# A two-layer graph network with residual norms: fewer dummy products, x in five transfers, and a last chunk closed tile by tile

### What is the reference?

```python
def _L0_gnn_ref(x, A, W1, b1, W2, b2):
    h = relu(A @ (x @ W1) + b1)
    return relu(A @ (h @ W2) + b2)

def _L1_gnn_ref(x, A, W1, W2, W3):
    A2 = A @ A
    A3 = A2 @ A
    return (A @ x @ W1 + A2 @ x @ W2 + A3 @ x @ W3) / 3.0

x = _layernorm(x + _L0_gnn_ref(x, adj, ...))
x = _layernorm(x + _L1_gnn_ref(x, adj, ...))
```

### What does the change do?

Seven dummy products run instead of twelve. x comes in five transfers instead of four: W1 with tiles 0 and 1 on ScalarE's queue, and tiles 2 and 3, 4 to 7, 8 to 11 and 12 to 15 on SyncE's queue. The third group of x is split after the first tile of hop 0 and not before it. The last chunk is closed in three pieces (tiles 0 and 1, tile 2, tile 3): the products that bring the residual into the three banks all stand ahead of the products that turn the tiles; statistics, moments and variance follow piece by piece; ScalarE scales and stores piece 0, VectorE scales pieces 1 and 2, which SyncE stores.

```diff
-X_SPLIT = (0, 0, 0, 3)
-WARM = 12
+X_SPLIT = (0, 0, 1, 3)
+
+LEAD = 2
+WARM = 7
...
+PIECES = (slice(0, 2), slice(2, 3), slice(3, 4))
...
+        def piece_bank(piece):
+
+            if piece == 2:
+                return pair[:, 0, 0:D].rearrange("p (t d) -> p t d", d=D)
+            return weighted[:, 0:half_tiles, :] if piece == 0 else turned[:, 0:1, :]
+
+        def last_tiles(piece):
+
+            return slice(TILES - TPC + PIECES[piece].start, TILES - TPC + PIECES[piece].stop)
...
-            for g in range(1, len(X_GROUPS)):
-                part = slice(1 + X_GROUPS[g][0], 1 + X_GROUPS[g][1])
+            for g, (first, last) in enumerate(X_GROUPS):
+                part = slice(1 + (first or LEAD), 1 + last)
                 sp.dma_start(lead[:, part, :], lead_in[:, part, :]).then_inc(lead_sems[g], 16)
...
+            for piece in range(1, len(PIECES)):
+                tiles = last_tiles(piece)
+                sp.wait_ge(last_normalised, piece)
+                sp.dma_start(out_rows[:, tiles, :], nodes[:, tiles, :]).then_inc(out_stored, 16)
...
+            pool.wait_ge(normalised, whole_groups * TPC)
+            for piece, part in enumerate(PIECES):
+                pool.wait_ge(variance_ready, whole_groups * HALVES + piece + 1)
+                nc.gpsimd.tensor_tensor(rstd[:, part], variance[:, part], exponent[:, part], ALU.pow
+                                        ).then_inc(rstd_ready, 1)
...
             def first_products(g):
 
-                pe.wait_ge(lead_sems[g], 16)
                 first, last = X_GROUPS[g]
                 for t in range(first, last):
+                    if t == 0:
+                        pe.wait_ge(lead_first, 16)
+                    if t == (first or LEAD):
+                        pe.wait_ge(lead_sems[g], 16)
...
-            for half in range(HALVES):
-                bank = last_banks[half]
-                tiles = last_hop_groups[CHUNKS - 1 + half]
-                nc.tensor.matmul(bank[:, 0:half_tiles, :], ident[:], nodes[:, tiles, :], start=True, stop=False)
-                pe.wait_ge(chunk_evacuated, HOPS * CHUNKS + half)
-                for t in range(half_tiles):
-                    k = half * half_tiles + t
-                    last = nc.tensor.matmul(bank[:, t, :], chunk_t[:, k * P:(k + 1) * P], ident[:],
-                                            start=False, stop=(t == half_tiles - 1))
+            for piece in range(len(PIECES)):
+                nc.tensor.matmul(piece_bank(piece), ident[:], nodes[:, last_tiles(piece), :], start=True, stop=False)
+            for piece, part in enumerate(PIECES):
+                pe.wait_ge(chunk_evacuated, HOPS * CHUNKS + part.start // half_tiles)
+                for t in range(part.start, part.stop):
+                    last = nc.tensor.matmul(piece_bank(piece)[:, t - part.start, :], chunk_t[:, t * P:(t + 1) * P],
+                                            ident[:], start=False, stop=(t == part.stop - 1))
                 last.then_inc(post_multiplied, 1)
...
-            first = slice(0, 1 + X_GROUPS[0][1])
-            act.dma_start(lead[:, first, :], lead_in[:, first, :]).then_inc(lead_sems[0], 16)
+            first = slice(0, 1 + LEAD)
+            act.dma_start(lead[:, first, :], lead_in[:, first, :]).then_inc(lead_first, 16)
...
+            act.wait_ge(shift_ready, whole_groups * HALVES + 1)
+            for t in range(half_tiles):
+                nc.scalar.activation(nodes[:, TILES - TPC + t, :], weighted[:, t, :], ACT.Identity, bias=shift[:, t:t + 1],
+                                     scale=rstd[:, t:t + 1]).then_inc(normalised, 1)
+            tiles = last_tiles(0)
+            act.wait_ge(normalised, whole_groups * TPC + half_tiles)
+            act.dma_start(out_rows[:, tiles, :], nodes[:, tiles, :]).then_inc(out_stored, 16)
...
-            for half in range(HALVES):
-                dve.wait_ge(post_multiplied, HOPS * CHUNKS + half)
-                norm_stats(hop, c, half, last_banks[half])
-                norm_moments(hop, c, half)
-            for half in range(HALVES):
-                first = c * TPC + half * half_tiles
-                dve.wait_ge(rstd_ready, half_of(hop, c, half) + 1)
-                for t in range(half_tiles):
-                    at = half * half_tiles + t
-                    last = nc.vector.tensor_scalar(nodes[:, first + t, :], last_banks[half][:, t, :],
-                                                   moments[:, at, 0:1], rstd[:, at:at + 1], ALU.subtract, ALU.mult)
-                last.then_inc(last_normalised, 1)
+
+            done = HOPS * CHUNKS - 1
+            for piece, part in enumerate(PIECES):
+                m = whole_groups * HALVES + piece
+                dve.wait_ge(post_multiplied, done + piece + 1)
+                for t in range(part.start, part.stop):
+                    last = nc.vector.bn_stats(stats[:, t, :], piece_bank(piece)[:, t - part.start, :])
+                last.then_inc(stats_ready, 1)
+
+                dve.wait_ge(shift_ready, whole_groups * HALVES)
+                dve.wait_ge(stats_ready, m + 1)
+                for t in range(part.start, part.stop):
+                    last = nc.vector.bn_aggr(moments[:, t, :], stats[:, t, :])
+                last.then_inc(moments_ready, 1)
+                dve.wait_ge(moments_ready, m + 1)
+                nc.vector.tensor_scalar(variance[:, part], moments[:, part, 1], EPS, None, ALU.add
+                                        ).then_inc(variance_ready, 1)
+            norm_shift(HOPS - 1, CHUNKS - 1, 0)
+            for piece in range(1, len(PIECES)):
+                t = PIECES[piece].start
+                dve.wait_ge(rstd_ready, whole_groups * HALVES + piece + 1)
+                nc.vector.tensor_scalar(nodes[:, TILES - TPC + t, :], piece_bank(piece)[:, 0, :], moments[:, t, 0:1],
+                                        rstd[:, t:t + 1], ALU.subtract, ALU.mult).then_inc(last_normalised, 1)
```

More of the change, by code:

```diff
@@ L174, in graph_layers @@
         resident_in = [[sem(f"resident_in{c}_{j}") for j in range(GROUPS)] for c in range(CHUNKS)]
+        lead_first = sem("lead_first")
         lead_sems = [sem(f"lead_in{g}") for g in range(len(X_GROUPS))]
@@ L210, in graph_layers @@
         half_tiles = TPC // HALVES
-        last_hop_groups = [slice(c * TPC, (c + 1) * TPC) for c in range(CHUNKS - 1)]
-        last_hop_groups += [slice(t, t + half_tiles) for t in range(TILES - TPC, TILES, half_tiles)]
-        last_banks = [weighted, turned]
         halves = [slice(h * half_tiles, (h + 1) * half_tiles) for h in range(HALVES)]
@@ L275, in _ @@
             sp.dma_start(par[:, V3:], params[:, V3:]).then_inc(layer_1_in, 16)
[L276 to L280, removed]
-                sp.dma_start(out_rows[:, tiles, :], nodes[:, tiles, :]).then_inc(out_stored, 16)
-            sp.wait_ge(out_stored, 16 * len(last_hop_groups))
+            for c in range(CHUNKS - 1):
+                tiles = slice(c * TPC, (c + 1) * TPC)
+                sp.wait_ge(normalised, (CHUNKS + c + 1) * TPC)
+                sp.dma_start(out_rows[:, tiles, :], nodes[:, tiles, :]).then_inc(out_stored, 16)
+            for piece in range(1, len(PIECES)):
+                tiles = last_tiles(piece)
+                sp.wait_ge(last_normalised, piece)
+                sp.dma_start(out_rows[:, tiles, :], nodes[:, tiles, :]).then_inc(out_stored, 16)
+            sp.wait_ge(out_stored, 16 * (CHUNKS - 1 + len(PIECES)))
         @block.gpsimd
@@ L291, in _ @@
             pool.wait_ge(exponent_ready, 1)
-            for m in range((whole_groups + 1) * HALVES):
+            for m in range(whole_groups * HALVES):
                 n, half = m // HALVES, m % HALVES
@@ L612, in _ @@
                 visits(n)
-            hop, c = HOPS - 1, CHUNKS - 1
-            for half in range(HALVES):
-                dve.wait_ge(post_multiplied, HOPS * CHUNKS + half)
-                norm_stats(hop, c, half, last_banks[half])
-                norm_moments(hop, c, half)
-            for half in range(HALVES):
-                first = c * TPC + half * half_tiles
-                dve.wait_ge(rstd_ready, half_of(hop, c, half) + 1)
-                for t in range(half_tiles):
-                    at = half * half_tiles + t
-                    last = nc.vector.tensor_scalar(nodes[:, first + t, :], last_banks[half][:, t, :],
-                                                   moments[:, at, 0:1], rstd[:, at:at + 1], ALU.subtract, ALU.mult)
-                last.then_inc(last_normalised, 1)
+            done = HOPS * CHUNKS - 1
[19 more added lines that the diff above has]
+                                        rstd[:, t:t + 1], ALU.subtract, ALU.mult).then_inc(last_normalised, 1)
 def kernel(x, adj, L0_gnn_W1, L0_gnn_b1, L0_gnn_W2, L0_gnn_b2, L1_gnn_W1, L1_gnn_W2, L1_gnn_W3):
```

### What did one profiled run look like?

The page is one execution under the profiler, slowest core; times in us unless marked ns, Lnnn a source line. Parts: engine busy times, 40 slices in busy tenths (PEclk is TensorE's granted clock), DMA queues, the critical chain, the costliest instruction groups (busy, mean ns, idle before and its releaser), DMA issues.

```text
span 255.6 us, 3768 instructions
## 1 busy us (share of the span) xinstructions
PE 248.9 (97%) x1160; PEld 206.6 (81%) x1160; DVE 200.7 (79%) x391; ACT 191.2 (75%) x335; POOL 16.3 (6%) x23
## 2 busy tenths in 40 slices
PE   8999999999999999999999999999999999999992
PEld 8878888888888888877888888888888888888871
DVE  0699898896878999898877777777676767889854
ACT  2699888887768878879687877867686867687850
POOL 1000000000003030230000000000000000203032
PEclk9999999999999999999999999999999999999997
DMA  7999999920000000000000000000000000010101
GB/s 228 360 389 385 386 385 388 397 95 0 0 3 1 1 0 3 0 0 1 3 1 0 0 0 3 0 0 1 4 0 0 0 3 0 0 42 3 42 27 56
DMA packets 11108, 20.49 MB, mean 80 GB/s; under 512 B 1232, under 2 KB 1872, under 8 KB 10960
## 3 DMA queue, kind: packets, MB, share of 16 engines
q1 hardware_dynamic: 10944, 19.93, 21.5%
q10 hardware_dynamic: 144, 0.33, 0.4%
HBM read 19.20 MB, written 1.05 MB: 79 GB/s over the span
## 4 chain that ended last, share of the span: by engine, by line
PE 92%; DVE 4%; ACT 2%; issue 1%; POOLq 0%; DVEq 0%; ACTq 0%
PE filters L369 19%; PE filters L362 19%; PE filters L363 19%; PE pair L369 9%; PE pair L362 9%; PE pair L363 9%; PE weighted L337 3%; PE filters L378 2%; PE turned L339 2%; DVE ring_low L603 2%; ACT ring_high L495 1%; PE pair L310 1%; DVE operand_low L562 1%; DVE stats L524 0%; PE turned L310 0%
## 5 line engine op out<-in xcount | busy, mean ns | idle before, releaser
L603 DVE TENSOR_TENSOR ring_low<-adj,ring_high 128x512 fp32r<-128x512 f32 x240 | 159.6, 687 | 34.2 <-ACT ring_high L495 31.5
L495 ACT ACTIVATE ring_high<-adj 128x512 fp32r<-128x512 f32 x240 | 148.3, 628 | 31.2 <-PE filters L363 17.7
L362 PE MATMUL filters<-ring_high,operand_low 128*128 128x512 f32 x156 | 62.0, 397 | 0.4 <-ACT ring_high L495 0.4
L369 PE MATMUL filters<-ring_low,operand_high 128*128 128x512 f32 x156 | 61.0, 391 | 0.0
L363 PE MATMUL filters<-ring_high,operand_high 128*128 128x512 f32 x156 | 60.8, 389 | 0.0
L369 PEld LDWEIGHTS filters<-ring_low,operand_high 128*128 128x128 f32 x156 | 29.3, 188 | 6.7 <-DVE ring_low L603 0.4
L362 PEld LDWEIGHTS filters<-ring_high,operand_low 128*128 128x128 f32 x156 | 29.3, 188 | 6.1 <-issue 0.6
L363 PEld LDWEIGHTS filters<-ring_high,operand_high 128*128 128x128 f32 x156 | 29.3, 188 | 5.7
L362 PE MATMUL pair<-ring_high,operand_low 128*128 128x512 f32 x84 | 33.3, 396 | 0.0
L369 PE MATMUL pair<-ring_low,operand_high 128*128 128x512 f32 x84 | 33.0, 393 | 0.2
L363 PE MATMUL pair<-ring_high,operand_high 128*128 128x512 f32 x84 | 32.7, 390 | 0.0
(11 more groups left out here) (75 smaller groups left out, 210.4 us busy)
## 6 DMA issues: line engine op xcount, KB each, us to landing
adj<-a_t SPq DMA_DIRECT2D x48, 256.0 KB, 9.7
resident_raw<-a_t SPq DMA_DIRECT2D x16, 256.0 KB, 9.7
nodes<-x_rows SPq DMA_DIRECT2D x1, 1024.0 KB, 12.0
lead<-lead_in SPq DMA_DIRECT2D x3, 256.0 KB, 4.0
out_rows<-nodes SPq DMA_DIRECT2D x3, 256.0 KB, 2.4
lead<-lead_in ACTq DMA_DIRECT2D x1, 320.0 KB, 3.9
out_rows<-nodes SPq DMA_DIRECT2D x2, 128.0 KB, 1.9
lift_raw<-lifts SPq DMA_DIRECT2D x1, 128.0 KB, 11.8
```

Of the source, the lines that this page charges most:

```text
L362: nc.tensor.matmul(bank, y_low, a_high, start=first, stop=False)
L369: used = nc.tensor.matmul(bank, y_high, a_low, start=False, stop=last)
L495: nc.scalar.activation(ring_high[:, n % RING, :], source, ACT.Copy).then_inc(high_ready, 1)
L603: nc.vector.tensor_tensor(ring_low[:, n % RING, :], source, ring_high[:, n % RING, :].bitcast(F32), ALU.subtract).then_inc(low_ready, 1)
```

### How fast was the old version?

| | us |
|---|---|
| time, median of 3 runs (lowest to highest) | 256.29 (255.92 to 257.0) |
| the profiled execution's own time | 257.38 |
| its span in the trace | 255.6 |
| TensorE busy | 248.9 (97%) |
| VectorE busy | 200.7 (79%) |
| ScalarE busy | 191.2 (75%) |
| GpSimd busy | 16.3 (6%) |

### What was expected?

The kernel was taken to be bound by TensorE, 97% busy. The start's -1.4 us and the close's +0.2 us summed as 256.3 - 1.4 + 0.2 = 255.1 us, with a range of 254.2 to 256.6.

### Did it help?

New time over old: 0.9976, so close to no change.

| | before | after |
|---|---|---|
| time, median of 17 runs each (lowest to highest), us | 256.45 (255.92 to 257.3) | 256.0 (255.37 to 256.77) |
| ratio, 95% interval | | 0.9976 (0.9965 to 0.9987) |
| the profiled execution's own time, us | 257.38 | 256.48 |
| its span, us | 255.6 | 254.7 |

The change gained 0.24% by the ratio, about 0.6 us (the medians differ by 0.45), where 1.2 us were forecast. The profiled execution of before took longer than all 17 runs in the table, that of after longer than all but two of its own, so neither trace stands for its kernel's median; the two differ by 0.9 us.

What follows compares the result with a forecast made beforehand.

Steps and rivals of the forecast that it cites:

- the last store: Close: the last store is half of the 128 KB that took 1.9 us, for which 0.1 us was taken off.
- Five dummies fewer, and a split of x out of the first tile's way, save 1.4 us: Start: seven dummies end at 4.25 us, products of x and VectorE's run come earlier; counted as -1.4 us.
- last product of x: Start: five products move into slow time in place of five dummies, so the products end 1.1 us earlier.
- the moved split: Start: the third group's split leaves the first tile's way; VectorE's run to the first resident tile begins some 1.4 us earlier.
- The clock rises at 7.2 us: Start: TensorE goes from 1.2 to 2.4 GHz near 7.2 us, assumed to stay there after the change.
- What the start saves carries to the end: Whole kernel: TensorE hardly idle outside the first 14 us and last 7 us, so the start's -1.4 us counts in full.
- The close adds 0.2 us: Close: delayed statistics, a third variance and waits, against one tile behind the last power and a smaller store; +0.2 us.
- the first statistics: Close: 0.43 us of residual products moves ahead of the turning ones, delaying the first statistics by 0.35 us.
- one tile behind it instead of two: Close: one tile of 0.41 us instead of two stands behind the last power, counted as a gain.
- The strongest way to a slower kernel: Start: x lands after the dummies, TensorE idles, products end at 11.6 us instead of 10.5; 257.6 us; slower has chance 0.14.

### Why the gain was half of the predicted one

The main cause: the start saves the 1.4 us that were forecast, but the stream of the adjacency takes about 0.5 us of them back in the second chunk of hop 0, and the close costs 0.45 us where 0.2 were forecast. 1.4 - 0.5 - 0.45 leaves 0.45 us; measured were 0.6 us (ratio 0.9976, interval 0.9965 to 0.9987), 256.0 us instead of the forecast 255.1. So the step that failed is that the start's saving carries to the end; beside it, a term of the close was mis-sized, that of the last store.

The sizes come from seven traces, one execution each: of the kernel before, of the whole change, and of the five other kernels that were made from these two. The fixed points in them are the weightings of the first two chunks of hop 0 (TensorE's products with the layer's weights, once per chunk), the last product with the adjacency, and the end of the span.

**Five dummies fewer, and a split of x out of the first tile's way, save 1.4 us: right, at the same clock.** The clock of TensorE goes from 1.2 to 2.4 GHz at another moment in each execution: in seven traces the spacing of the product records halved, from 0.213 to 0.112 us, at 4.6 to 7.2 us. Three traces with the old start reach the weighting of the first chunk at 24.03, 24.22 and 25.32 us, with the rise at 4.64, 5.04 and 7.22: half a microsecond later for each microsecond that the clock rises later. Four with the new start reach it at 22.88, 23.21, 23.38 and 23.30 us, with the rise at 5.12, 5.82, 6.16 and 4.78; the last of these is the whole change. Held against the old start at the same rise, interpolated on its three traces, the first three gain 1.38, 1.40 and 1.40 us. Their last product of x ended 1.12 us earlier, where 1.1 were forecast; the other 0.3, put down to the moved split, were not tried by themselves. The fourth gains only 0.8, and not for its early clock alone: its transfers landed later. TensorE waited 0.1 us for the third part of x, which landed at 6.34 us (5.81 to 5.95 in the other three), and ScalarE 0.6 us for the first tile of the adjacency, which landed at 7.61 (7.10 to 7.31, without a wait).

**The clock rises at 7.2 us: a reading of one execution taken for the kernel's.** The profiled execution of before took 257.38 us where the median is 256.45; its clock rose latest of all seven. It did no harm to the forecast 1.4 us, which held the same rise for both kernels, but two traces taken as they come would have shown the start as 2.0 us better. The Trainium skill, in "TensorE: Matmul & The Clock Gate", Part 1: The HAM clock gate, says that the moment varies from run to run, by about half a microsecond either way. The traces agree that it varies and show more, 2.6 us between the earliest and the latest.

**What the start saves carries to the end: wrong, and the step that failed.** It was argued from TensorE, which hardly stands idle behind the first 14 us in the trace of before. That says that nothing makes it wait at its present pace of start, not how much sooner it could have started. The transfers land one tile each 0.68 us, and within a chunk TensorE takes a tile each 0.68 us, so a lead at the start runs straight against the landings. In the trace of before, ScalarE began the tiles that it splits for the ring 0.8 to 2.4 us after they had landed, up to 35 us, and only one, landed at 25.11 us, after 0.1 us: that was the slack. After the change it began them 0.1 to 0.6 us after landing from 11.7 us on. Following the landings that closely is not yet a loss: with the old start and the earliest rise of the clock, at 4.64 us, it did so from 14 us on, and TensorE lost nothing (11.79 us between the weightings). In the chain of waits after the change the loss comes with one late tile. Near 25 us it landed 2.0 us after the one before it; ScalarE waited 1.3 us for it, and TensorE's lead over the kernel before fell from 2.02 us to 1.41. From the weighting of the first chunk to that of the second, the three kernels with the old start (before, before with the new close, and before with three transfers fewer) took 11.78 to 11.79 us; the three with the new start and the whole stream (the whole change, the new start alone, and the whole change without ScalarE's last store) took 12.39, 12.23 and 12.26. With the whole change and three of the 64 transfers left out, the stretch was 11.78 again, the lead of 2.11 us over the kernel before stayed whole through the second chunk (1.99 at the start of the close), and the kernel measured 0.9958 of before instead of 0.9976. Leaving out the same transfers in the kernel before gave 0.9994. The intervals of 0.9958 and 0.9976 overlap, so it is these stretches between the weightings, and not the times, that show the stream as the cause.

**The close adds 0.2 us: right in sign, half in size.** From the start of the last hop product to the end of the span, kernels with the old close took 7.36 to 7.45 us, with the new one and both its stores 7.80 to 7.96. Of the 0.45 us in the whole change, 0.23 lie ahead of the issue of the last store, near the 0.3 forecast for that part, but by other sizes, so the nearness is partly luck: the first statistics came 0.14 us later and not 0.35, the last of GpSimd's three powers in a row, which the sum had not named, ended 0.47 later, and one tile behind it instead of two gave 0.31 back. The other 0.2 are the store, the term that was mis-sized: it was to gain 0.1 us by its half size, and it landed after 2.16 us, where the last store of 128 KB had taken 1.95. With ScalarE's store of 128 KB left out, the same 64 KB landed after 1.81 us. So, by that one execution without it, ScalarE's store does not run beside the last one for free. The Trainium skill, in "DMA: Bandwidth & Descriptors", Issuing engines are not separate DMA queues, says that transfers of all issuing engines run on the same 16 engines and interleave; the 0.35 us agree.

**The strongest way to a slower kernel:** a clock that rises only behind all products of x because TensorE idles ahead of them. It did not come: the first product followed the last dummy without a gap, at 4.20 us, in all four traces with the new start, since W1 with two tiles had landed by 3.66 to 3.82 us.

The new close alone by time (ratio 1.0011, interval 0.9995 to 1.0026) does not settle its cost; that rests on the traces. What delays the one tile near 25 us was not tried and stays open.

### What carries over to other kernels?

A bound engine without idle time shows that its suppliers keep up, not by how much: before a saving at the start is carried to the end, compare when each transfer lands with when it is used, tile by tile, for as long as the stream and the bound engine run at the same pace. If the rise of TensorE's clock lies within the stretch that is changed, compare traces at the same moment of rise, or many runs. A store issued on a second queue still delays the one that ends the kernel, here by 0.28 to 0.35 us.

### What did the runs show of the hardware?

In all seven traces the adjacency's landings, 0.68 us apart, have a late step between 23.8 and 25.7 us, of 1.2 to 2.3 us, while the bytes per us stay the same. Each time an instruction transfer of 16 KB, 1.09 to 1.13 us long, starts 2.2 to 2.6 us ahead of the late landing; in the kernel after it is the q8 line of the queues from 22.5 to 25.5 us (packets, MB, share of 16 engines):

```profile
q1 hardware_dynamic: 631, 1.14, 103.0%
q8 instruction: 1, 0.02, 2.3%
```

The semaphore of each tile's transfer counts 16 parts. Of the late tile in the kernel after, 15 parts had landed by 24.02 us and the last at 25.39; in the kernel before, 15 by 24.11 and the last at 25.11. So one part of 16 holds up the tile. That code loading is what delays that part fits this, but it is only argued: no run moved that transfer.
